# Second attention of a transformer kernel: the value products of a step in two halves of 256 columns

## The chip, the cores and the metric

The kernel runs on one core of a Trainium2 chip. The metric is the device time of one execution in microseconds (us): before the change the median of three runs is 2108.1, from 2099.98 to 2110.27. The core has five engines that run their own instruction streams and meet at semaphores: TensorE (PE) for matrix products, VectorE (DVE), ScalarE (ACT), GpSimd (POOL) and SyncE (SP), which here issues the DMAs. TensorE's products go to PSUM, which has eight banks of 512 columns.

## The reference

Six layers run over one sequence of 2048 rows with 128 features: a mixture of experts, a causal attention, the same mixture again, a second mixture, a second attention and that second mixture again. The change touches the second attention only, with 16 heads of 8 features and no mask:

```python
qkv = jnp.einsum('nsd,ed->nse', x, qkv_w) + qkv_b
qkv = qkv.reshape(N, S, H, 3, hd).transpose(3, 0, 2, 1, 4)
q, k, v = (qkv[0], qkv[1], qkv[2])
...
energy = jnp.einsum('nhqd,nhkd->nhqk', q, k)
attention = jax.nn.softmax(energy / jnp.sqrt(jnp.float32(hd)), axis=-1)
out = jnp.einsum('nhqk,nhkd->nhqd', attention, v)
out = out.transpose(0, 2, 1, 3).reshape(N, S, H * hd)
out = jnp.einsum('nsd,ed->nse', out, fc_w) + fc_b
```

Here S is 2048, H is 16 and hd is 8.

## The kernel before

The heads go in four groups of four (`HG`), the queries in four chunks of 512 columns (`QT`), which makes 16 tiles (`NT1`). A tile goes through the 16 blocks of 128 keys (`NB`): one block is one step (`step`, called from `attn1` on TensorE). The four heads of a group lie in four row groups of 32 partitions in the arrays `STK`.

The softmax subtracts each query's largest score. For that, TensorE computes every score twice: once for the maximum, with queries as rows (line 572, `max_unit`), and once for the exponential, with keys as rows (line 484, `scores`), where the maximum found is already an added row of the queries. The maxima of a tile are found while the tile before is computed: 64 products of 512 columns per tile, four in a step. Each goes to one of the banks 5, 6 and 7 in turn, VectorE reduces it along its row (line 1040), and a semaphore gives the bank back (`free_bank`, `mused`). The maxima of the very first tile, and a quarter of the second tile's, are found ahead of the steps (80 products).

A step's scores for the next key block are two parts of two heads each: part 0 (heads 0 and 1) in banks 0 and 1, part 1 (heads 2 and 3) in banks 2 and 3. ScalarE takes the exponential of each part in one instruction of 1024 columns (line 773). When both are done TensorE multiplies them by the values (line 497, `values`): four column groups of 32, one per head, each an f32 product that appears as two instructions, so 8 of 512 columns, summed over the tile's 16 steps in bank 4. Line numbers in the profile are those of the listing below.

TensorE's program is written out for all tiles, in this order within a step: scores part 0, maxima 0 and 1, scores part 1, values, maxima 2 and 3. Maximum number i of a step is that of head i of the group, so it lies in row group i. Three steps in a tile have more: at step 0 the values wait until VectorE has copied the sums of the tile before out of bank 4 (line 992, `oev`); after step 2 the copied sums are transposed (line 589) for VectorE's normalisation (lines 997 and 1000); at step 12 (`MAX_STEP`) the maxima found are transposed (`max_turn`, two filling products and a transpose, lines 565 and 583), VectorE splits them in two parts (lines 1053 and 1055), and SP sends them through memory into the query rows of the next tile (lines 262 and 269). In the last tile, and after step 12 of the tile before it, the steps have no maxima: these are 20 steps.

VectorE runs through the same turns in the same order (`span`), in a loop of two tiles; ScalarE runs a loop of 64 steps.

Of the kernel before, what the change touches and what calls it, by code (L numbers as in the profile page):

```python
# [47 lines left out]
def macaron(nc, a, out):  # L48
    nc.disable_value_cache = True
    ctx = ExitStack()  # L50
    with ctx:
# [147 lines left out]
        TURNS = NB * NQ + 2  # L199

        FIRST_MAX = [(n, i, b, h) for n, blocks in ((0, BPT), (1, 1)) for i in range(NQ) for b in range(blocks) for h in range(HG)]
        BURST, TURN_BURST = 16, 2
        FIRST_TURN = HG * BPT * NQ + NQ
        ATT0 = {"attn0": 1, "attn1": 0}
# [76 lines left out]
        def _(pe):  # L281
# [207 lines left out]
                                        skip_group_check=True)  # L489
                ins.then_inc(s[L]["qk"], 1)  # L490

            def values(L, hg, buf, kb, c0, first, last):

                for j in range(HG):
                    at = (kb * H + hg * HG + j) * (HD + 1)
                    m = min(VW, NB * H * (HD + 1) - at)
                    ins = pe.matmul(PS[j * VW:j * VW + m, 4, c0:QT], values_flat[:, at:at + m], prob[:, buf, j, 0:QT - c0],  # L497
                                    start=first, stop=last, skip_group_check=True)
                ins.then_inc(s[L]["pv"], 1)

            def attn0():
                L = "attn0"
                q = s[L]
                steps = [(hg, qt, kb) for hg in range(NHG) for qt, kb in CAUSAL]
                pe.wait_ge(s_mask, 2)
                pe.wait_ge(q["xe"], 2 * NQ)

                def later_stack(x):
                    hg, w, g = LATER[x]
                    pe.wait_ge(q["ye"], x)  # L510
                    if x > 0:
                        pe.wait_ge(q["ao"], LATER_AT[x][1] + 1)
                    expand(hg, w, g, 5, q["yp"])

                def unit_scores(u):
                    hg, qt, kb = steps[u // 2]
                    c0 = max(0, kb - BPT * qt) * P
                    if kb == 0 and u % 2 == 0 and hg == 1:
                        pe.wait_ge(q["ye"], (hg - 1) * 2 * NQ + 2 * (qt + 1))
                    if kb == 0 and u % 2 == 0 and hg == 2 and qt == 0:  # L520
                        pe.wait_ge(q["ye"], len(LATER))
                    if u >= 3:
                        pe.wait_ge(q["ex"], u - 2)
                    scores(L, hg, qt * QT + c0, kb, QT - c0, CBANK[u % 3], u % 2, kb >= BPT * qt)

                def turn_out(n):
                    pe.wait_ge(q["oev"], n + 1)
                    pe.wait_ge(q["ao"], n + 1)
                    if n < NQ:
                        pe.wait_ge(q["ye"], sum(1 for step, _ in LATER_AT if step < TURN_AT[n]))  # L530
                    for b in range(BPT):
                        ins = pe.transpose(PS[:, 5, b * P:(b + 1) * P], OS[:, b * P:(b + 1) * P], IDN[:, :])
                    ins.then_inc(q["ot"], 1)

                for u in range(3):
                    unit_scores(u)
                pe.wait_ge(q["one"], 1)
                for i, (hg, qt, kb) in enumerate(steps):
                    n = hg * NQ + qt
                    for u in (2 * i + 3, 2 * i + 4):  # L540
                        if u < 2 * len(steps):
                            unit_scores(u)
                    j = kb - BPT * qt
                    pe.wait_ge(q["ex"], 2 * i + 2)
                    if i == 0:
                        pe.wait_ge(q["vev"], NQ)
                    elif kb == 0:
                        pe.wait_ge(q["oev"], n)
                    values(L, hg, i % 3, kb, max(0, j) * P, kb == 0, j == BPT - 1)
                    if kb == TURN_STEP and n > 0:  # L550
                        turn_out(n - 1)
                    for x, (at, _) in enumerate(LATER_AT):
                        if at == i:
                            later_stack(x)
                turn_out(NT1 - 1)

            def attn1():
# [37 lines left out]
                def step(n, k, t, units, turning):  # L595

                    turn_at = 2 if units else 0
                    target, quarter = (n + 1, k // HG + 1) if k < MAX_STEP else (n + 2, 0)
                    following, kk = (n, k + 1) if k + 1 < NB else (n + 1, 0)

                    def unit(i):
                        if units:
                            max_unit(t + i + (1 if turning and i >= turn_at else 0), target, quarter, i, k % NQ)

                    def ahead(part):
                        if following == NT1:
                            return
                        if kk == 0 and part == 0:
                            pe.wait_ge(q["row"], DMA * MPARTS * (following + 1))
                        pe.wait_ge(q["ex"], 2 * NB * n + 2 * k + 1 + part)  # L610
                        tile_scores(following, kk, part)

                    ahead(0)
                    unit(0)
                    unit(1)
                    ahead(1)
                    if k == 0 and n > 0:
                        pe.wait_ge(q["oev"], n)
                    pe.wait_ge(q["ex"], 2 * NB * n + 2 * k + 2)
                    values(L, n // NQ, k % 2, k, 0, k == 0, k == NB - 1)  # L620
                    if turning:
                        max_turn(t + turn_at, n + 1)
                    unit(2)
                    unit(3)
                    return t + (4 if units else 0) + (1 if turning else 0)

                def has_units(n, k):
# [156 lines left out]
        def _(v):  # L784
# [247 lines left out]
            def attn1():  # L1032
# [31 lines left out]
                def span(n, base, t, ks, units):  # L1064

                    for k in ks:
                        if k == 0 and (not isinstance(n, int) or n > 0):
                            evacuate(L, n - 1, n * NB)
                        turning = k == MAX_STEP and units(k - 1)
                        if turning:  # L1070
                            max_tile((base, t), n + 1)
                        for i in range(NQ):
                            if turning and i == (2 if units(k) else 0):
                                max_parts((base, t), n + 1)
                                t += 1
                            if units(k):
                                max_unit((base, t), k // HG + 1 if k < MAX_STEP else 0, i, k % NQ)
                                t += 1
                        if k == TURN_STEP and (not isinstance(n, int) or n > 0):
                            turned((base, t), n - 1)  # L1080
                            t += 1
                    return t
# [164 lines left out]
```

## Time and profile before

| | |
|---|---|
| median of three runs | 2108.1 us |
| profiled execution | 2096.84 us |
| its span, first to last instruction | 2095.0 us |
| mean granted clock of TensorE | 0.916 |
| PE, PE weight loads, DVE, ACT, POOL busy | 88%, 47%, 71%, 64%, 5% |
| chain that ended last, by engine | PE 73%, DVE 17%, issue 4%, ACT 3% |

Busy shares are means over the whole span, and the six layers have different limits; the rows below are of the second attention, from about 1149.7 us on. A group in the costliest groups names its line, engine, operation, tiles and shape, then the busy time in us and the mean ns of one. The clock of TensorE is granted in tenths of full speed.

### The profile page before, as it was taken

How to read it: one execution, taken by the hardware profiler on the slowest of the kernel's cores; microseconds unless marked ns; L12 is line 12 of the kernel's file. 1: busy time of each engine (PE TensorE's matmuls, PEld its weight loads, DVE VectorE, ACT ScalarE, POOL GpSimd, SP SyncE). 2: the span in 40 equal slices, each digit the busy share in tenths (PEclk: the TensorE clock that was granted, in tenths of full speed). 3: DMA queues.
4: the chain of work that ended last, by engine and by line, in shares of the span. 5: the costliest groups of instructions: out<-in, count | busy, mean ns of one | idle time of the engine just before them, and what ended most of it. 6: DMA issues, size and time to landing. Idle time of an engine off the chain costs nothing.

```text
span 2095.0 us, 31619 instructions
## 1 busy us (share of the span) xinstructions
PE 1833.2 (88%) x10000; PEld 982.0 (47%) x10000; DVE 1496.4 (71%) x2654; ACT 1334.1 (64%) x1780; POOL 115.2 (5%) x143
## 2 busy tenths in 40 slices
PE   2999889999995999799979888888888888886998
PEld 2777633333334777677745222222222222224776
DVE  6988952200007888988878989779889899955887
ACT  1777745898892777645533777657667677784554
POOL 6000000000005000310000000000000000004000
PEclk9999975999996999889975999779889899997999
DMA  5000000000001000000000000000000000000000
GB/s 133 1 0 0 1 11 0 1 1 1 1 1 61 1 0 0 0 1 0 0 0 1 2 2 1 1 1 1 2 1 1 1 2 2 1 2 0 6 5 10
DMA packets 20455, 13.64 MB, mean 7 GB/s; under 512 B 6464, under 2 KB 17440, under 8 KB 20352
## 3 DMA queue, kind: packets, MB, share of 16 engines
q1 hardware_dynamic: 20352, 12.22, 2.1%
q8 instruction: 70, 1.15, 0.2%
q14 instruction: 33, 0.27, 0.0%
HBM read 10.90 MB, written 1.31 MB: 6 GB/s over the span
## 4 chain that ended last, share of the span: by engine, by line
PE 73%; DVE 17%; issue 4%; ACT 3%; DVEq 1%; DMA 1%; SPq 0%; ACTq 0%
PE PS L497 18%; PE PS L331 16%; PE PS L349 12%; PE PS L572 12%; DVE PM L1040 8%; PE PS L484 6%; DVE XN L823 3%; PE PS L398 2%; PE PS L488 1%; PE PS L338 1%; ACT SCR L764 1%; PE PS L420 1%; PE PS L309 1%; DVE ST L798 1%; PE PS L293 1%
## 5 line engine op out<-in xcount | busy, mean ns | idle before, releaser
L1040 DVE TENSOR_REDUCE PM<-PS 128x1 f32<-128x512 f32 x1024 | 638.7, 684 | 95.9 <-PE PS L572 89.1
L773 ACT ACTIVATE SCR<-PS 128x1024 f32<-128x1024 f32 x512 | 519.0, 1024 | 239.8 <-PE PS L484 239.8
L572 PE MATMUL PS<-STK,STK 32*128 32x512 f32 x1024 | 385.1, 534 | 98.0 <-DVE PM L1040 88.6
L497 PE MATMUL PS<-SCR,VA 128*32 128x512 f32 (+1 forms) x3328 | 452.9, 618 | 10.1 <-DVE OS L992 9.7
L484 PE MATMUL PS<-STK,STK 32*128 32x512 f32 (+1 forms) x1664 | 406.4, 506 | 9.1 <-ACT SCR L773 3.6
L331 PE MATMUL PS<-XS,WS 128*128 (+1 forms) x1536 | 398.4, 407 | 11.6 <-ACT XN L713 8.9
L572 PEld LDWEIGHTS PS<-STK,STK 32*128 32x128 f32 x1024 | 159.7, 199 | 445.3 <-DVE PM L1040 402.7
L699 ACT CAST HS<-XN 128x512 fp32r<-128x512 f32 x384 | 235.8, 618 | 181.6 <-DVE XN L898 181.6
L331 PEld LDWEIGHTS PS<-XS,WS 128*128 128x128 f32 x1536 | 298.1, 196 | 89.1 <-issue 16.4
L764 ACT ACTIVATE SCR<-PS 128x1024 f32<-128x1024 f32 (+3 forms) x320 | 262.1, 933 | 58.5 <-PE PS L488 44.1
L349 PE MATMUL PS<-HS,WS 128*128 128x512 f32 x1152 | 282.8, 390 | 7.3 <-DVE HS L902 7.3
L902 DVE TENSOR_TENSOR HS<-XN,HS 128x512 fp32r<-128x512 f32 x384 | 259.2, 689 | 16.3
L898 DVE TENSOR_TENSOR XN<-XN,PS 128x512 f32<-128x512 f32 x384 | 252.3, 683 | 3.6 <-ACT XN L713 3.3
L349 PEld LDWEIGHTS PS<-HS,WS 128*128 128x128 f32 x1152 | 215.6, 188 | 56.1 <-DVE HS L902 7.9
L484 PEld LDWEIGHTS PS<-STK,STK 32*128 32x128 f32 x1664 | 160.0, 191 | 144.7 <-ACT SCR L764 99.5
L713 ACT ACTIVATE XN<-PS,B 128x512 f32<-128x512 f32 x256 | 169.6, 685 | 0.4 <-PE PS L331 0.3
L992 DVE COPY OS<-PS 128x512 f32<-128x512 f32 x32 | 22.0, 687 | 186.0 <-PE PS L497 186.0
L497 PEld LDWEIGHTS PS<-SCR,VA 128*32 128x32 f32 x3328 | 67.2, 111 | 113.6 <-ACT SCR L773 50.9
L293 PE MATMUL PS<-IDN,XN 128*128 128x128 f32 x96 | 24.3, 406 | 85.1 <-DVE XN L823 85.1
L914 DVE TENSOR_TENSOR XN<-XN,PS 128x512 f32<-128x512 f32 x128 | 85.9, 687 | 16.3 <-PE PS L331 14.3
L1158 POOL TENSOR_TENSOR WS<-W,WS 128x512 fp32r<-128x512 f32 x64 | 73.4, 1147 | 5.1
L716 ACT ACTIVATE XN<-PS 128x512 f32<-128x512 f32 x128 | 69.2, 593 | 0.0
(130 smaller groups left out, 942.0 us busy)
## 6 DMA issues: line engine op xcount, KB each, us to landing
W<-in_L_ffn_w SPq DMA_DIRECT2D x16, 256.0 KB, 5.7
W<-in_L_ffn_W SPq DMA_DIRECT2D x8, 256.0 KB, 3.8
W<-in_L_ffn_W SPq DMA_DIRECT2D x8, 128.0 KB, 3.9
out<-X SPq DMA_DIRECT2D x4, 256.0 KB, 2.3
WA<-in_wa SPq DMA_DIRECT2D x2, 256.0 KB, 3.6
XN<-in_headspread SPq DMA_DIRECT2D x1, 512.0 KB, 3.5
STK<-max_rows SPq DMA_DIRECT2D x32, 8.0 KB
CON<-in_sel SPq DMA_DIRECT2D x1, 384.0 KB, 6.0
```

The source lines that it names most:

```text
L331: ins = pe.matmul(PS[:, 4 + c, :], wa[x][:, e, c * P:(c + 1) * P], XS[:, y, bass.ds(g * QT, QT)], start=(i == 0), stop=(i == 2))
L349: ins = pe.matmul(PS[:, 0, :], wb[x][:, e, c, :], HS[:, e % 2, c, y, :], start=(e == 0 and c == 0 and i == 0), stop=last)
L484: ins = pe.matmul(PS[:, bank + i, 0:width], STK[1][rows(j), hg, kb * P:(kb + 1) * P], STK[0][rows(j), hg, q0:q0 + width], start=True, stop ...
L497: ins = pe.matmul(PS[j * VW:j * VW + m, 4, c0:QT], values_flat[:, at:at + m], prob[:, buf, j, 0:QT - c0], start=first, stop=last, skip_gro ...
L572: pe.matmul(PS[:, 5 + turn % 3, :], STK[0][j, hg, q0:q0 + P], STK[1][j, hg, i * QT:(i + 1) * QT], start=True, stop=True).then_inc(q["mps"], 1)
L699: nc.scalar.copy(HS[:, e % 2, c, 0, :], raw[:, 4 - C + c, :]).then_inc(q["hi"], 1)
L713: nc.scalar.activation(raw[:, c, :], PS[:, 4 + c, :], ACT.Gelu, bias=B1[:, e, c:c + 1]).then_inc(q["raw"], 1)
L764: nc.scalar.activation(prob[:, i % 3, 2 * part:2 * part + 2, 0:w], PS[:, bank:bank + 2, 0:w], ACT.Exp, scale=SCALE0).then_inc(q["ex"], 1)
L773: nc.scalar.activation(prob[:, k % 2, 2 * part:2 * part + 2, :], PS[:, 2 * part:2 * part + 2, :], ACT.Exp, scale=SCALE1).then_inc(q["ex"], 1)
L898: v.tensor_tensor(h, h, PS[:, 2 + e % 2, :], ALU.mult).then_inc(q["gated"], 1)
L902: v.tensor_tensor(HS[:, e % 2, c, 1, :], raw[:, 4 - C + c, :], HS[:, e % 2, c, 0, :].bitcast(F32), ALU.subtract).then_inc(q["hid"], 1)
L1040: v.tensor_reduce(PM[:, (k % HG) * BPT + quarter, i:i + 1], PS[:, 5 + turn[1] % 3, :], AX_X, ALU.max).then_inc(q["mused"], 1)
```

## The change

The values of a step are computed in two halves of 256 columns (`half_values`). The first stands behind scores part 0 and two maxima, the second behind scores part 1 and two maxima. The maxima of a step are taken in the order of heads 2, 3, 0, 1 (`ORDER`), on VectorE alike. `values`, which the first attention still uses, leaves its semaphore to its caller.

```diff
--- before.py
+++ after.py
@@ -199,6 +199,7 @@
         TURNS = NB * NQ + 2
 
         FIRST_MAX = [(n, i, b, h) for n, blocks in ((0, BPT), (1, 1)) for i in range(NQ) for b in range(blocks) for h in range(HG)]
+        ORDER = (2, 3, 0, 1)
         BURST, TURN_BURST = 16, 2
         FIRST_TURN = HG * BPT * NQ + NQ
         ATT0 = {"attn0": 1, "attn1": 0}
@@ -489,14 +490,24 @@
                                         skip_group_check=True)
                 ins.then_inc(s[L]["qk"], 1)
 
-            def values(L, hg, buf, kb, c0, first, last):
+            def values(hg, buf, kb, c0, first, last):
 
                 for j in range(HG):
                     at = (kb * H + hg * HG + j) * (HD + 1)
                     m = min(VW, NB * H * (HD + 1) - at)
                     ins = pe.matmul(PS[j * VW:j * VW + m, 4, c0:QT], values_flat[:, at:at + m], prob[:, buf, j, 0:QT - c0],
                                     start=first, stop=last, skip_group_check=True)
-                ins.then_inc(s[L]["pv"], 1)
+                return ins
+
+            def half_values(hg, buf, kb, half):
+                c0 = half * QT // 2
+                for j in range(HG):
+                    at = (kb * H + hg * HG + j) * (HD + 1)
+                    m = min(VW, NB * H * (HD + 1) - at)
+                    ins = pe.matmul(PS[j * VW:j * VW + m, 4, c0:c0 + QT // 2], values_flat[:, at:at + m],
+                                    prob[:, buf, j, c0:c0 + QT // 2], start=(kb == 0 and half == 0), stop=(kb == NB - 1),
+                                    skip_group_check=True)
+                return ins
 
             def attn0():
                 L = "attn0"
@@ -546,7 +557,7 @@
                         pe.wait_ge(q["vev"], NQ)
                     elif kb == 0:
                         pe.wait_ge(q["oev"], n)
-                    values(L, hg, i % 3, kb, max(0, j) * P, kb == 0, j == BPT - 1)
+                    values(hg, i % 3, kb, max(0, j) * P, kb == 0, j == BPT - 1).then_inc(q["pv"], 1)
                     if kb == TURN_STEP and n > 0:
                         turn_out(n - 1)
                     for x, (at, _) in enumerate(LATER_AT):
@@ -600,7 +611,7 @@
 
                     def unit(i):
                         if units:
-                            max_unit(t + i + (1 if turning and i >= turn_at else 0), target, quarter, i, k % NQ)
+                            max_unit(t + i + (1 if turning and i >= turn_at else 0), target, quarter, ORDER[i], k % NQ)
 
                     def ahead(part):
                         if following == NT1:
@@ -613,15 +624,16 @@
                     ahead(0)
                     unit(0)
                     unit(1)
-                    ahead(1)
                     if k == 0 and n > 0:
                         pe.wait_ge(q["oev"], n)
                     pe.wait_ge(q["ex"], 2 * NB * n + 2 * k + 2)
-                    values(L, n // NQ, k % 2, k, 0, k == 0, k == NB - 1)
+                    half_values(n // NQ, k % 2, k, 0)
                     if turning:
                         max_turn(t + turn_at, n + 1)
+                    ahead(1)
                     unit(2)
                     unit(3)
+                    half_values(n // NQ, k % 2, k, 1).then_inc(q["pv"], 1)
                     return t + (4 if units else 0) + (1 if turning else 0)
 
                 def has_units(n, k):
@@ -1074,7 +1086,7 @@
                                 max_parts((base, t), n + 1)
                                 t += 1
                             if units(k):
-                                max_unit((base, t), k // HG + 1 if k < MAX_STEP else 0, i, k % NQ)
+                                max_unit((base, t), k // HG + 1 if k < MAX_STEP else 0, ORDER[i], k % NQ)
                                 t += 1
                         if k == TURN_STEP and (not isinstance(n, int) or n > 0):
                             turned((base, t), n - 1)
```

TensorE, second attention, one step in the middle of a tile, before: `STK_49,STK_50` are scores, `STK_50,STK_49` the products for the maxima, `SCR,VA` the values.

```order
L572 MATMUL PS<-STK_50,STK_49 128x512 [waits attn1_mused] x2
L484 MATMUL PS<-STK_49,STK_50 128x512 [waits attn1_ex]
L484 MATMUL PS<-STK_49,STK_50 128x512
L572 MATMUL PS<-STK_50,STK_49 128x512 [waits attn1_mused] x2
L484 MATMUL PS<-STK_49,STK_50 128x512 [waits attn1_ex]
L484 MATMUL PS<-STK_49,STK_50 128x512
L497 MATMUL PS<-SCR,VA 32x512 [waits attn1_ex]
L497 MATMUL PS<-SCR,VA 32x512 x3
```

The same place after the change:

```order
L485 MATMUL PS<-STK_49,STK_50 128x512 [waits attn1_ex]
L485 MATMUL PS<-STK_49,STK_50 128x512
L583 MATMUL PS<-STK_50,STK_49 128x512 [waits attn1_mused] x2
L507 MATMUL PS<-SCR,VA 32x256 [waits attn1_ex]
L507 MATMUL PS<-SCR,VA 32x256 x3
L485 MATMUL PS<-STK_49,STK_50 128x512 [waits attn1_ex]
L485 MATMUL PS<-STK_49,STK_50 128x512
L583 MATMUL PS<-STK_50,STK_49 128x512 [waits attn1_mused] x2
L507 MATMUL PS<-SCR,VA 32x256 x4
```

The second scores now stand behind the first half of the values, and each half stands behind two maxima; the second half waits for nothing.

TensorE, step 12 of a tile, where the maxima found (`MX`) are transposed, before:

```order
L484 MATMUL PS<-STK_49,STK_50 128x512 [waits attn1_ex]
L484 MATMUL PS<-STK_49,STK_50 128x512
L497 MATMUL PS<-SCR,VA 32x512 [waits attn1_ex]
L497 MATMUL PS<-SCR,VA 32x512 x3
L565 MATMUL PS<-MASK 128x512 [waits attn1_mused,attn1_mx]
L565 MATMUL PS<-MASK 128x512
L583 MATMUL PS<-IDN,MX 16x128
L572 MATMUL PS<-STK_50,STK_49 128x512 [waits attn1_mused] x2
```

The same place after the change:

```order
L507 MATMUL PS<-SCR,VA 32x256 [waits attn1_ex]
L507 MATMUL PS<-SCR,VA 32x256 x3
L576 MATMUL PS<-MASK 128x512 [waits attn1_mused,attn1_mx]
L576 MATMUL PS<-MASK 128x512
L594 MATMUL PS<-IDN,MX 16x128
L485 MATMUL PS<-STK_49,STK_50 128x512 [waits attn1_ex]
L485 MATMUL PS<-STK_49,STK_50 128x512
L583 MATMUL PS<-STK_50,STK_49 128x512 [waits attn1_mused] x2
L507 MATMUL PS<-SCR,VA 32x256 x4
```

The transposition has moved ahead of the second scores; it stands behind half of the step's values, and the other half is behind the maxima after it.

## Rows read from the trace of the kernel before

**Rows 1.** The page's costliest groups, the row maxima

```profile
L1040 DVE TENSOR_REDUCE PM<-PS 128x1 f32<-128x512 f32 x1024 | 638.7, 684 | 95.9 <-PE PS L572 89.1
```

**Rows 2.** Stretches: length, busy time of PE, PEld, DVE, ACT, POOL, then PEclk

```profile
1149.70:1861.80 712.10, 606.78 (x3897) 192.42 (x3901) 614.29 (x1031) 489.12 (x480) 0.00 (x0) 0.93 0.01 1
...
1350.00:1360.00 10.00, 9.16 (x41) 2.49 (x37) 5.72 (x10) 4.62 (x6) 0.00 (x0) 0.50 0.00 0
```

**Rows 3.** Timeline, one step at full clock: start, duration, engine, line [idle before]

```profile
1223.35 0.50 PE L572 MATMUL PS<-STK,STK 32*128 32x512 f32 x2
...
1223.88 2.49 DVE L1040 TENSOR_REDUCE PM<-PS 128x1 f32<-128x512 f32 x4 [0.23 <-PE PS L572]
1223.96 1.02 ACT L773 ACTIVATE SCR<-PS 128x1024 f32<-128x1024 f32 x1 [0.45 <-PE PS L484]
...
1224.63 0.50 PE L572 MATMUL PS<-STK,STK 32*128 32x512 f32 x1 [0.43 <-DVE PM L1040]
...
1224.63 0.49 PE L484 MATMUL PS<-STK,STK 32*128 32x512 f32 x2
...
1225.06 1.07 PE L497 MATMUL PS<-SCR,VA 128*32 128x512 f32 x8
...
1226.06 0.50 PE L572 MATMUL PS<-STK,STK 32*128 32x512 f32 x2
```

**Rows 4.** Timeline of TensorE, first attention, diagonal blocks at the full clock

```profile
579.03 0.64 PE L497 MATMUL PS<-SCR,VA 128*32 128x256 f32 x8
579.60 0.51 PE L484 MATMUL PS<-STK,STK 32*128 32x512 f32 x4
580.04 0.43 PE L497 MATMUL PS<-SCR,VA 128*32 128x128 f32 x8
```

**Rows 5.** Timeline of TensorE at the half clock: first attention, then second

```profile
318.77 1.08 PE L497 MATMUL PS<-SCR,VA 128*32 128x256 f32 x8
319.79 0.79 PE L398 MATMUL PS<-HI,EX 32*128 32x512 f32 x1
...
1354.47 0.79 PE L572 MATMUL PS<-STK,STK 32*128 32x512 f32 x2
...
1356.05 0.79 PE L572 MATMUL PS<-STK,STK 32*128 32x512 f32 x1 [0.35 <-DVE PM L1040]
...
1356.77 1.94 PE L497 MATMUL PS<-SCR,VA 128*32 128x512 f32 x8
1358.64 0.79 PE L572 MATMUL PS<-STK,STK 32*128 32x512 f32 x2
```

**Rows 6.** Timeline at a tile's start: the copy out, the values behind it

```profile
1334.59 0.68 DVE L992 COPY OS<-PS 128x512 f32<-128x512 f32 x1
...
1335.33 1.93 PE L497 MATMUL PS<-SCR,VA 128*32 128x512 f32 x8 [0.70 <-DVE OS L992]
```

**Rows 7.** Timeline of SP's queue: the first, second and fifteenth sending of maxima

```profile
1187.12 0.33 SPq L262 DMA_DIRECT2D max_rows<-MS  x1
...
1232.94 0.32 SPq L262 DMA_DIRECT2D max_rows<-MS  x1
...
1861.78 0.31 SPq L262 DMA_DIRECT2D max_rows<-MS  x1
```

**Rows 8.** Timeline of VectorE around step 12 and around the normalisation

```profile
1229.29 1.29 DVE L1040 TENSOR_REDUCE PM<-PS 128x1 f32<-128x512 f32 x2 [0.21 <-PE PS L572]
...
1233.15 2.49 DVE L1040 TENSOR_REDUCE PM<-PS 128x1 f32<-128x512 f32 x4 [0.23 <-DVE MS L1055]
...
1250.14 1.29 DVE L1040 TENSOR_REDUCE PM<-PS 128x1 f32<-128x512 f32 x2 [0.22 <-PE PS L572]
...
1252.74 3.68 DVE L1040 TENSOR_REDUCE PM<-PS 128x1 f32<-128x512 f32 x6 [0.46 <-issue]
```

**Rows 9.** Timeline of ScalarE, steps without maxima

```profile
1878.66 3.77 ACT L773 ACTIVATE SCR<-PS 128x1024 f32<-128x1024 f32 x4 [0.19 <-PE PS L484]
1882.60 1.94 ACT L773 ACTIVATE SCR<-PS 128x1024 f32<-128x1024 f32 x2 [0.17 <-PE PS L484]
```

## The prediction, made before the changed kernel was run

> **What bounds the kernel now.** I read the page's costliest groups first, then the stretch of the second attention in the table of stretches, then one step in the order of time. A maxima product is called M0 to M3 by its place in a step, the two pairs of scores S0 and S1, the value products V.
>
> The largest group of VectorE is the 1024 row maxima, all in the second attention [rows 1]. In the stretch that holds 944 of them (the other 80 come ahead of it) VectorE is busy 614.3 of 712.1 us, more than ScalarE and about as long as TensorE, whose granted clock averages 0.93 [rows 2]. So two engines are close to full, and neither is full: the reason is a loop through both.
>
> The step shows it [rows 3]. M2 and M3 start at 1223.35. The first reduction starts at 1223.88, 0.53 later. Three PSUM banks carry the maxima, so M1 of the step waits until that first reduction has given its bank back, at 1224.63, 0.75 after it began; the row says that TensorE sat idle 0.43 for it. V follows at 1225.06, 0.43 on, and M2 and M3 of the next period at 1226.06, 1.00 on. The loop is 0.53 + 0.75 + 0.43 + 1.00 = 2.71 us. VectorE's four reductions in a row take 2.49 with a mean of 0.68 for one [rows 1, 3], so one follows another in (2.49 - 0.68) / 3 = 0.60; six in 3.68 give the same [rows 8]. Four need 2.40, so VectorE waits 0.31 in each step, because all four maxima come within a stretch and then a block of values of 1.00 lies in front of the next.
>
> A tile of 16 steps takes 45.82 (1187.12 to 1232.94) at the full clock and 48.19 in the mean of 14 [rows 7]. The difference, 2.37 x 14 = 33 us, is what stretches at the half clock cost (granted 0.50, the level of 1.2 GHz): there a step lasts 1354.47 to 1358.64 = 4.17, so 33 / 1.46 = 23 of the steps ran so [rows 2, 5].
>
> **The change part by part.**
>
> *Values in halves.* A step has 16 products of 256 columns in place of 8 of 512. The first attention has such blocks on its causal diagonal: 8 products of 256 columns from 579.03 to 579.60 = 0.57 at the full clock, and 318.77 to 319.79 = 1.02 at the half clock [rows 4, 5]. Against 1.00 and 1.87 for a whole block [rows 3, 5], two halves cost 0.14 and 0.17 more per step.
>
> These rows hold the change between row tiles (scores) and column tiles (values), of which a step now has four, not two. The Trainium skill (TensorEngine Tiling (Array Packing), Key Properties) says that changing the tiling mode drains the engine, which speaks against the change; by that rule alone each further pair of changes costs a drain. The 0.14 is this price as the trace has it. The bound above it is that a half costs a whole block, 1.00; the one below is half a block, 0.50. I take 0.57, the row of the same shape between the same neighbours.
>
> *Maxima and scores side by side.* With the new order 2, 3, 0, 1 the maxima of heads 2 and 3 go out behind S0 (heads 0 and 1), and those of heads 0 and 1 behind S1. All four products of a group then lie in different row groups. Four scores in different row groups take 579.60 to 580.04 = 0.44 to the next values [rows 4], as two do now (0.43). Before, M0 had to run behind S0 in its own row group.
>
> *The new step at the full clock.* TensorE needs 2 x (0.43 + 0.57) = 2.00, VectorE 4 x 0.60 = 2.40, ScalarE about 4 exponentials in 3.77 for two steps, so 1.89 [rows 9]. VectorE is the largest; does it now stay fed? The second maximum of a pair starts when the maximum three before it has been reduced, 0.75 after that reduction began. The next pair's first maximum starts 0.43 + 0.57 = 1.00 later, and its result can be read 0.53 after that: 0.75 + 1.53 = 2.28 after the start of reduction i. It is reduction i + 4, due at 4 x 0.60 = 2.40. It is there 0.12 early. The waited one itself is there at 0.75 + 0.53 = 1.28 and due at 1.80. So VectorE runs without a gap, a step is 2.40 and TensorE idles 0.2 twice. The waiting maximum holds back, in TensorE's order, its half of the values and the next scores; those scores have ScalarE's slack of 0.5 per step. The first half still waits for both exponentials of the step, so it begins no sooner than V did: the halves help VectorE's supply, not ScalarE's.
>
> *At the half clock* TensorE is the bound: 2 x (0.72 + 1.02) = 3.48 for 4.17, with 0.72 from S1 (1356.05) to V (1356.77) [rows 5]. The bank comes back 1.58 after a maximum started there (1354.47 to 1356.05), under the 1.74 of a half step.
>
> *A tile.* VectorE's sum: 64 x 0.60 = 38.4; the copy of the output, 0.68 [rows 6]; the step with the maxima's transposition, 3.86 for four reductions, so 1.46 more; the normalisation, 2.60 for two, so 1.40 more [rows 8]. Together 41.94 against 45.82: 3.88 per tile, and 944 / 64 = 14.75 tiles make 57 us. At the tile's start the first half waits for that copy as V does today (0.70 idle, [rows 6]); by the chain above the half goes out 0.77 late, and the next maximum reaches VectorE 0.04 late, so that wait is now hidden by two reductions. The maxima's transposition moves ahead of S1, behind the first half only; VectorE reaches the parts of the maxima no later, and the DMAs behind them (two per tile on SP's queue) get their data no later in the step, with three steps of 2.40 until the next tile's first scores need them.
>
> *The slow stretches.* If as many steps stay at the half clock, each costs 1.08 rather than 1.46 over a full one: 8 us back. If none does: 33. The longest begins at a tile's start: behind the wait of 0.70 for the copy the block of values takes 1.93 [rows 6], and a wait of 0.43 for a bank came just ahead. TensorE's idling there gets a little shorter (0.2 and 0.77); I take 15.
>
> *The end.* The last 20 steps have no maxima. Now they go at ScalarE's pace, (1882.60 - 1878.66) / 2 = 1.97 [rows 9]. In the new order S1 stands behind the first half, which waits for the exponential of the step before: 0.57 + 0.61 from scores to exponential + 1.02 for it [rows 3] + 0.07 to the release = 2.27. That is 0.30 x 20 = 6 us lost.
>
> Sum: 57 + 15 - 6 = 66. The profiled execution took 2096.84 (span 2095.0), so its like would take 2031. The median shown is 2108.1, 11 above; 2108 - 66 = 2042 is my prediction. Its own range goes from 50 (as many slow steps, and 0.04 more per step for waits that do not meet exactly: 57 + 8 - 6 - 9) to 84 (no slow step): 2024 to 2058.
>
> **Rivals.**
>
> *The halves cost more than the row.* TensorE has 0.2 per half to spare, so a half may grow from 0.57 to 0.77 for nothing; beyond that TensorE is the bound. At 0.87, 0.30 above the row, the step is 2.60: 0.11 x 236 = 26, with 8 from slow steps and 12 lost at the end, 22 gained: 2086. For it: twice as many changes of tiling. Against it: the rows of that shape.
>
> *Reductions don't follow at 0.60.* If one takes its 0.68 whenever it is fed from alternating pairs, four need 2.72 and nothing is won but 8 in slow steps, less 6: 2106. For it: the group's mean. Against it: four and six in a row.
>
> *The clock, which ends on the other side.* TensorE's wait for a bank comes twice per step instead of once, and its dense block of 1.00 is cut in two. The trace has the clock fall to half at a tile's start, after idling [rows 6]. If the new rhythm keeps it low, a tile is 41.94 + 16 x 1.08 f for a share f of steps; it is slower than 48.19 beyond f = 0.36. At f = 0.5 a tile takes 50.6: 2.4 x 14.75 + 6 = 41 more, 2149. For it: the falls today. Against it: the same products lie in 2.40 instead of 2.71, and the single idle times are halved. The Trainium skill (TensorE: Matmul & The Clock Gate, A second HAM failure mode: psum-queue depth-cycling) tells of a kernel whose short idling between groups of products made the clock swing between its levels; that is this rival.
>
> **How the numbers follow.** Forecast 0.77, dearer halves 0.13, slower reductions 0.04, the clock 0.06. The first two are faster by more than 0.5% (10.5 us, about what a measurement of this kernel can tell from no change), less a little for the edge of the second: 0.89 faster, 0.05 within, 0.06 slower. The range 2012 to 2084 holds the forecast's own and most of the dearer halves; its low end lies a little under the fastest run shown (2099.98) less 84.
>
> **What would show it.** Right: steps of 2.40 at the full clock with no gap between reductions; maxima that wait about 0.2 on TensorE, each second one; half blocks of 0.57; tiles of 42; end steps of 2.27. Wrong: VectorE idle in front of reductions at the full clock, half blocks above 0.77, or many more stretches at the half clock. The forecast fails if VectorE's gaps stay, whatever closes the loop then.

## The result and the profile after

The changed kernel takes 2001.96 us (median of 10 runs, 1999.64 to 2004.2), the kernel before 2110.31 (10 runs, 2099.98 to 2126.57): a ratio of the means of 0.9479, 95% interval 0.9455 to 0.9503. Ratios here and below leave out runs more than 1.5% above the fastest of the same kernel. It is faster by 108 us, where 66 was forecast, and lies below the low end of the range, 2012. The profiled execution takes 2002.05 us, its span is 2000.2, and TensorE's granted clock is 0.936 in the mean.

The page's costliest groups, to be read beside [rows 1] (line 1052 is the old 1040, line 583 the old 572; line 507 is the halves):

```profile
L1052 DVE TENSOR_REDUCE PM<-PS 128x1 f32<-128x512 f32 x1024 | 620.0, 682 | 16.2 <-PE PS L583 11.2
...
L583 PE MATMUL PS<-STK,STK 32*128 32x512 f32 x1024 | 382.9, 515 | 9.1 <-DVE PM L1052 3.9
...
L507 PE MATMUL PS<-SCR,VA 128*32 128x256 f32 (+2 forms) x4096 | 327.1, 391 | 12.4 <-DVE OS L1004 9.7
```

VectorE sat idle in front of its maxima for 95.9 us in all before, and for 16.2 now. The same stretch in both kernels, from the second to the last sending of maxima (14 tiles), in the table of stretches (length; busy time of PE, PEld, DVE, ACT, POOL; PEclk; DMA share; GB/s); first before:

```profile
1187.10:1861.80 674.70, 575.93 (x3684) 182.65 (x3688) 582.32 (x978) 460.70 (x452) 0.00 (x0) 0.93 0.01 1
```

And after:

```profile
1183.70:1762.60 578.90, 564.03 (x5479) 241.79 (x5478) 563.93 (x978) 461.47 (x452) 0.00 (x0) 1.00 0.01 2
```

VectorE is busy for 563.93 of 578.90 us: it is the bound now, and TensorE never leaves the full clock there. Two half steps in the timeline, beside [rows 3] (start, duration, engine, line):

```profile
1229.88 3.67 DVE L1052 TENSOR_REDUCE PM<-PS 128x1 f32<-128x512 f32 x6
...
1230.42 0.50 PE L485 MATMUL PS<-STK,STK 32*128 32x512 f32 x2
...
1230.42 0.69 PE L583 MATMUL PS<-STK,STK 32*128 32x512 f32 x2
...
1231.04 0.64 PE L507 MATMUL PS<-SCR,VA 128*32 128x256 f32 x8
1231.61 0.50 PE L485 MATMUL PS<-STK,STK 32*128 32x512 f32 x2
```

From scores to scores it is 1231.61 - 1230.42 = 1.19, so a step takes 2.38. The half block takes 0.57 (1231.04 to 1231.61), and the reductions run on without a gap, six in 3.67. The two maxima of the pair span 0.69 where one alone takes 0.50: the second starts 0.19 behind the first, on a bank it waited for, and the first is still running meanwhile. That is why the profile shows no idle time there.

SP's queue gives the tiles, beside [rows 7]:

```profile
1183.70 0.33 SPq L263 DMA_DIRECT2D max_rows<-MS  x1
...
1224.88 0.32 SPq L263 DMA_DIRECT2D max_rows<-MS  x1
...
1266.57 0.31 SPq L263 DMA_DIRECT2D max_rows<-MS  x1
...
1762.63 0.31 SPq L263 DMA_DIRECT2D max_rows<-MS  x1
```

Tiles last 41.18 and 41.69 in turn, and (1762.63 - 1183.70) / 14 = 41.35 in the mean. Before, tiles at the full clock alternate too: 45.82 to the second sending of [rows 7], then 46.31 to the next one:

```profile
1279.25 0.31 SPq L262 DMA_DIRECT2D max_rows<-MS  x1
```

With the stretches at the half clock the mean was 48.19. The two profiled spans differ by 94.8, and the landmarks share it out:

| part of the span | before | after | difference |
|---|---|---|---|
| up to the first sending of maxima | 1137.26 | 1138.30 | +1.0 |
| first to second sending | 49.86 | 45.40 | -4.5 |
| 14 tiles | 674.66 | 578.93 | -95.7 |
| last sending to last copy (lines 992, 1004) | 37.6 | 42.0 | +4.4 |
| the rest | 195.6 | 195.6 | 0 |

Of the 95.7, about 65 come from the shorter tile at the full clock and about 31 from stretches at the half clock that are gone. This split is an estimate: before the change, seven tiles of 45.8, six of 46.3 and a last one of 45.2 would take 643.5 at the full clock. The clock fell five times in those 14 tiles, each time just behind the wait for the copy at a tile's start. The medians differ by 13.5 us more than the profiled executions, because the profiled one of before (2096.84) lies that far below its kernel's median. The changed kernel's granted clock is between 0.934 and 0.939 in all of its runs in this comparison; the old one's went from 0.878 to 0.930 in the seven runs beside the first experiments. So the 13.5 lie with the old kernel, whose runs differ in how long they stay at the half clock; in which part of the program is not shown, as only one of them has a trace.

### The profile page after: what moved, and what is told of

Same layout as the page of the kernel before. It is cut to its first block, busy times and chain, and to the rows that moved or that the text cites. A ratio compares the mean times of both kernels' runs of the same rounds, so it can differ in the third digit from the quotient of the medians.

```text
span 2000.2 us, 35715 instructions
## 1 busy us (share of the span) xinstructions
PE 1828.5 (91%) x12048; PEld 1048.9 (52%) x12048; DVE 1476.8 (74%) x2654; ACT 1337.5 (67%) x1780; POOL 115.0 (6%) x143
## 4 chain that ended last, share of the span: by engine, by line
PE 57%; DVE 24%; issue 14%; ACT 3%; DVEq 1%; SPq 0%; DMA 0%; ACTq 0%
PE PS L332 16%; DVE PM L1052 14%; PE PS L350 13%; PE PS L498 7%; PE PS L485 6%; DVE XN L835 3%; PE PS L583 2%; PE PS L507 2%; PE PS L399 2%; PE PS L489 1%; PE PS L339 1%; ACT SCR L785 1%; ACT SCR L776 1%; PE PS L421 1%; PE PS L310 1%
## 5 line engine op out<-in xcount | busy, mean ns | idle before, releaser
L1052 DVE TENSOR_REDUCE PM<-PS 128x1 f32<-128x512 f32 x1024 | 620.0, 682 | 16.2 <-PE PS L583 11.2
L485 PE MATMUL PS<-STK,STK 32*128 32x512 f32 (+1 forms) x1664 | 397.7, 491 | 6.4 <-ACT SCR L776 3.5
L507 PE MATMUL PS<-SCR,VA 128*32 128x256 f32 (+2 forms) x4096 | 327.1, 391 | 12.4 <-DVE OS L1004 9.7
L485 PEld LDWEIGHTS PS<-STK,STK 32*128 32x128 f32 x1664 | 156.2, 186 | 324.6 <-issue 194.9
L914 DVE TENSOR_TENSOR HS<-XN,HS 128x512 fp32r<-128x512 f32 x384 | 259.1, 689 | 16.2
L583 PEld LDWEIGHTS PS<-STK,STK 32*128 32x128 f32 x1024 | 190.0, 189 | 48.3 <-issue 19.4
L498 PE MATMUL PS<-SCR,VA 128*32 128x512 f32 (+3 forms) x1280 | 160.4, 575 | 0.0
L507 PEld LDWEIGHTS PS<-SCR,VA 128*32 128x32 f32 (+3 forms) x4096 | 80.7, 108 | 139.5 <-issue 72.6
```

What stands on the lines that cost most here:

```text
L485: ins = pe.matmul(PS[:, bank + i, 0:width], STK[1][rows(j), hg, kb * P:(kb + 1) * P], STK[0][rows(j), hg, q0:q0 + width], start=True, stop ...
L507: ins = pe.matmul(PS[j * VW:j * VW + m, 4, c0:c0 + QT // 2], values_flat[:, at:at + m], prob[:, buf, j, c0:c0 + QT // 2], start=(kb == 0 a ...
L583: pe.matmul(PS[:, 5 + turn % 3, :], STK[0][j, hg, q0:q0 + P], STK[1][j, hg, i * QT:(i + 1) * QT], start=True, stop=True).then_inc(q["mps"], 1)
L914: v.tensor_tensor(HS[:, e % 2, c, 1, :], raw[:, 4 - C + c, :], HS[:, e % 2, c, 0, :].bitcast(F32), ALU.subtract).then_inc(q["hid"], 1)
L1052: v.tensor_reduce(PM[:, (k % HG) * BPT + quarter, i:i + 1], PS[:, 5 + turn[1] % 3, :], AX_X, ALU.max).then_inc(q["mused"], 1)
```

## The experiments

**The theory** after the result: the step became shorter because each pair of maxima has half a block of values behind it, which keeps VectorE fed; and the half clock went because most of TensorE's waits went. **The rivals:** the order of the heads, which puts four products side by side, makes the gain; or the halves alone do it; and for the clock, that the wait at a tile's start alone, or that of each step, makes it fall.

Beside the first four experiments the kernel before took 2073 to 2159 us in seven runs, so I read the tiles from the profiles and not only the medians. Part of such spread lies ahead of the second attention: in three of the profiles below (the kernels with the filled wait, with the longer wait, and with ScalarE's copy alone) the first sending of maxima comes at 1126.9 to 1127.9, in all the others at 1137.3 to 1141.3. In these three the granted clock from 320 to 360 us, in the first attention, is 0.81 or 0.82, in the others 0.50.

**The values as one block, everything else as in the changed kernel:**

```diff
-                    half_values(n // NQ, k % 2, k, 0)
...
                     unit(2)
                     unit(3)
-                    half_values(n // NQ, k % 2, k, 1).then_inc(q["pv"], 1)
+                    values(n // NQ, k % 2, k, 0, k == 0, k == NB - 1).then_inc(q["pv"], 1)
```

> The changed kernel's places for scores and maxima (heads 2, 3 behind the first scores, heads 0, 1 behind the second), but the values again as one block of 512 columns behind all of them. Theory (the gain comes from VectorE being fed evenly, which needs the values cut in two between the pairs): the second pair of maxima stands right behind the first, its second product waits for a bank, the loop through both engines is again 0.53 + 0.75 + 0.43 + 1.00 = 2.71 us per step, VectorE waits 0.3 per step, stretches at the half clock come back: 2100 to 2125. Rival (it is the four products side by side in four row groups, 0.36 less per step for TensorE, that count): steps of about 2.4, 2000 to 2040.

Measured: 2098.1 us (2090.26 to 2126.48), ratio 1.0048 (0.9877 to 1.0219): no gain shows, and the median lies just under what I expected. The timeline of one step:

```profile
1223.93 0.50 PE L583 MATMUL PS<-STK,STK 32*128 32x512 f32 x2
...
1224.50 2.48 DVE L1051 TENSOR_REDUCE PM<-PS 128x1 f32<-128x512 f32 x4 [0.26 <-PE PS L583]
1225.24 0.50 PE L583 MATMUL PS<-STK,STK 32*128 32x512 f32 x1 [0.46 <-DVE PM L1051]
1225.67 1.07 PE L498 MATMUL PS<-SCR,VA 128*32 128x512 f32 x8
1226.67 0.50 PE L485 MATMUL PS<-STK,STK 32*128 32x512 f32 x2
```

The old loop is back, with the last maximum in the place of the old M1: 0.57 + 0.74 + 0.43 + 1.00 = 2.74 per step, with 0.46 of idle TensorE and 0.26 of idle VectorE. The mean granted clock is 0.914 again, and two of its 14 tiles, of 58.8 and 69.0, ran largely at the half clock. Without the cut the order of the heads wins nothing; that rival falls.

**The old order of the heads with the halves:**

```diff
-        ORDER = (2, 3, 0, 1)
+        ORDER = (0, 1, 2, 3)
```

> The changed kernel with the maxima in the old order of heads 0, 1, 2, 3, so that each pair of maxima lies in the row groups of the scores just ahead of it. Theory: maxima and scores of a pair run one behind the other, 0.36 later, a half step of TensorE is 0.36 + 0.43 + 0.57 = 1.36 and a step 2.72, TensorE is the bound and hardly idles, so the clock stays at full: tiles of about 46, 2060 to 2075; with stretches at the half clock, about 2110. Rival (the halves alone do it): 2000 to 2012.

Measured: 2025.48 us (2015.0 to 2027.55), between the two expectations. The timeline of a half step:

```profile
1230.67 0.50 PE L485 MATMUL PS<-STK,STK 32*128 32x512 f32 x2
1231.00 0.39 PE L583 MATMUL PS<-STK,STK 32*128 32x512 f32 x2
...
1231.33 0.64 PE L507 MATMUL PS<-SCR,VA 128*32 128x256 f32 x8
1231.90 0.50 PE L485 MATMUL PS<-STK,STK 32*128 32x512 f32 x2
```

The maxima do run behind the scores, 0.33 later, but the values follow another 0.33 later and not 0.43: a half step is 1.23, not 1.36. I had added the full 0.43. Probably that holds only where the last products start together with the loads of their weights; here the loads begin at 1230.78, ahead of the products at 1231.00. TensorE is the bound at 2.46 to 2.5, and tiles take 42.8 and 43.3. So the halves bring most of the shorter tile (about 46.0 at the full clock to 43.0 in the mean) and the order of the heads the rest (to 41.35), about 1.7 x 14 = 24 us, which is the distance of the medians.

**The kernel before with its wait at a tile's start filled:**

```diff
                     if k == 0 and n > 0:
+                        if units:
+                            free_bank(t + 2)
+                            burst(5 + (t + 2) % 3, 3)
                         pe.wait_ge(q["oev"], n)
```

> The kernel before, with three filling products of 512 columns (bf16, the kind it has at the maxima's transposition) in a free maxima bank at the start of each tile, where TensorE waits for the copy of the sums. Theory on the clock, first form (the clock falls because of the wait of 0.7 at a tile's start): no stretch at the half clock is left, all tiles take 45.8, 2062 to 2075. Second form (the wait of 0.43 in each step is as much to blame): stretches remain, 2090 to 2115. Either way steps stay at 2.71.

Measured: 2069.4 us (2056.96 to 2070.26), where the old kernel on the same chip had a median of 2120.6 with runs down to 2072.95; the ratio of 0.9909 (0.9789 to 1.0029) does not tell a gain from none. The traces do: the stretch of 14 tiles takes 645.70 us where it took 674.70 before, 29 less. All four runs have a mean granted clock of 0.937 to 0.944, above every run of the old kernel beside them (0.878 to 0.930). That stretch, and a tile's start in the timeline of TensorE:

```profile
1176.20:1821.90 645.70, 553.61 (x3726) 177.60 (x3730) 581.46 (x979) 460.67 (x452) 0.00 (x0) 1.00 0.01 2
```

```profile
1231.29 0.49 PE L572 MATMUL PS<-STK,STK 32*128 32x512 f32 x1 [0.42 <-DVE PM L1043]
...
1231.89 0.82 PE L565 MATMUL PS<-MASK 128*128 128x512 bf16 x3
1232.64 1.07 PE L497 MATMUL PS<-SCR,VA 128*32 128x512 f32 x8
```

The granted clock is 1.00 throughout (0.93 in the kernel before), each tile takes 46.0 or 46.4, and the wait of 0.42 in each step is still there. So in this trace the waits in the steps alone do not bring the clock down; together with the unfilled wait at the tile's start they do, at five of 14 starts. The filling takes the wait away and adds products in one, and no run separates the two.

**The changed kernel with a longer wait at a tile's start:**

```diff
                         for i in range(NQ):
+                            if i == 2 and k == 0 and (not isinstance(n, int) or n > 0):
+                                evacuate(L, n - 1, n * NB)
```

with the same call removed from ahead of that loop.

> The changed kernel with VectorE's copy of the sums behind the first two reductions of the new tile instead of ahead of them, so that the first half of the values, and the scores and maxima behind it, wait 1.2 longer at each tile's start. Without a change of the clock: VectorE is empty for about 1.24 per tile, 15 tiles, 2002 + 19 = 2021. If a longer wait at a tile's start alone makes the clock fall: stretches at the half clock as before the change, 33 to 46 more, 2050 to 2070.

Measured: 2057.55 us (2054.28 to 2068.47). The stretch, and the timeline of TensorE behind the wait:

```profile
1172.70:1818.50 645.80, 615.06 (x5479) 241.58 (x5478) 571.52 (x979) 461.30 (x452) 0.00 (x0) 0.87 0.01 2
```

```profile
1227.92 0.64 PE L507 MATMUL PS<-SCR,VA 128*32 128x256 f32 x8 [1.90 <-DVE OS L1004]
...
1228.93 0.64 PE L507 MATMUL PS<-SCR,VA 128*32 128x256 f32 x8
...
1230.52 1.08 PE L507 MATMUL PS<-SCR,VA 128*32 128x256 f32 x8
```

The wait grew from 0.69 to 1.90, and within three half steps the half block takes 1.08 for 0.64: the clock has fallen. It falls so behind each of the 14 waits in this stretch, for 2 to 45 us, and is 0.87 over the whole. The stretch takes 66.9 more than the changed kernel's, of which 14 x 1.21 = 17 are the longer waits themselves; the medians differ by 56. So the halves do not keep the clock up by themselves: it also takes short waits at the tiles' starts.

**What the changed kernel still loses, and a faster one.** At the end the steps without maxima have become longer, and VectorE is the bound elsewhere. The first edit keeps the old order where there are no maxima:

```diff
+                    if not units and not turning:
+                        ahead(1)
...
+                        values(n // NQ, k % 2, k, 0, k == 0, k == NB - 1).then_inc(q["pv"], 1)
+                        return t
```

> The changed kernel, but the steps without maxima (20 at the end) keep the old order: both pairs of scores, then one block of values. Theory (there the halves only lengthen the chain from the exponential over the first half to the next scores): these steps go back from about 2.2 to 1.97 us, 4 to 5 us less than the changed kernel, 1996 to 1999. Rival (the end is longer for another reason, such as the row of maxima that arrives by DMA): 2001 to 2003.

Measured: 1998.68 us (1987.6 to 2000.61). The timeline of ScalarE at the end, first the changed kernel, then this one, beside [rows 9]:

```profile
1771.38 2.02 ACT L785 ACTIVATE SCR<-PS 128x1024 f32<-128x1024 f32 x2 [0.45 <-PE PS L485]
1773.57 2.03 ACT L785 ACTIVATE SCR<-PS 128x1024 f32<-128x1024 f32 x2 [0.16 <-PE PS L485]
```

```profile
1777.55 3.77 ACT L792 ACTIVATE SCR<-PS 128x1024 f32<-128x1024 f32 x4 [0.57 <-PE PS L485]
1781.50 3.77 ACT L792 ACTIVATE SCR<-PS 128x1024 f32<-128x1024 f32 x4 [0.19 <-PE PS L485]
```

A step takes 2.19 there in the changed kernel (2.27 was forecast) and 3.95 / 2 = 1.98 with the old order. From the last sending to the last copy it is 38.0 and not 42.0. The reason given for the longer end holds, though the medians differ by only 3 us and the runs of the two kernels overlap.

The second moves the scores back ahead of the half:

```diff
                     unit(1)
+                    ahead(1)
...
-                    ahead(1)
                     unit(2)
```

> The changed kernel with the second pair of scores back ahead of the first half of the values, as it stood ahead of the values before: the halves and the two pairs of maxima stay apart. Theory (what counts is that each pair of maxima has a half block behind it): VectorE stays fed, steps of 2.40 to 2.45, and the end is shorter by 4, 1997 to 2015. Rival (the four products in four row groups are needed on both sides of the half): TensorE's order costs 0.36 + 0.43 in one half and the waits no longer meet, 2.63 per step by the sum with serial products, about 2050.

Measured: 2021.16 us (2019.02 to 2022.7); tiles of 42.6 and 43.1. The timeline of TensorE in a step:

```profile
1241.30 0.77 PE L583 MATMUL PS<-STK,STK 32*128 32x512 f32 x2
1241.64 0.67 PE L485 MATMUL PS<-STK,STK 32*128 32x512 f32 x2
1242.24 0.64 PE L507 MATMUL PS<-SCR,VA 128*32 128x256 f32 x8
1242.81 0.50 PE L583 MATMUL PS<-STK,STK 32*128 32x512 f32 x2
1243.24 0.64 PE L507 MATMUL PS<-SCR,VA 128*32 128x256 f32 x8
```

The first half now starts 0.94 behind its maxima and the second 0.43 behind its own: 0.94 + 0.57 + 0.43 + 0.57 = 2.51 per step, TensorE's. Neither expectation met it: the serial scores cost less than the sum with 2.63 had it, and too much for 2.45. To split the scores as well as the values was right.

The third moves the copy of a tile's sums to ScalarE:

```diff
+                        if k % NB == 0 and k > 0:
+                            act.wait_ge(q["pv"], k)
+                            nc.scalar.copy(OS[:, :], PS[:, 4, :]).then_inc(q["oev"], 1)
```

> The changed kernel with the copy of a tile's sums out of bank 4 on ScalarE (written out for all steps, behind the second exponential of a tile's first step) instead of VectorE, all but the last one. Theory (VectorE is now the bound in every step): each of the 15 copies taken from it gives its 0.60 back, tiles of 40.75 for 41.35, 9 us, about 1993. Rival (TensorE's chain at a tile's start is the bound there, and the copy stands in it on either engine): 2000 to 2004.

Measured: 2001.85 us (1996.57 to 2006.9), no gain in the whole. Yet the tiles shrank, to 40.7 and 41.2, by 0.50 each, 7.0 in 14 tiles: VectorE is the bound. The profiled execution, the slowest of the six with 2006.9, shows what ate it, most of it at the end, in the timeline of TensorE and in the stretch behind it:

```profile
1754.89 1.07 PE L507 MATMUL PS<-SCR,VA 128*32 128x256 f32 x8 [0.60 <-ACT OS L787]
```

```profile
1756.73:1806.00 49.27, 49.27 (x284) 14.20 (x284) 0.55 (x2) 28.68 (x28) 0.00 (x0) 0.50 0.00 1
```

Behind the last tile's wait the half block takes 1.07, and the clock stays at 0.50 for the rest of the attention: from the last sending to the last copy it is 62.3 instead of 42.0. Three of the six runs took 2005.0 to 2006.9 at a mean granted clock of 0.929, the other three 1996.6 to 1998.7 at 0.935 to 0.937, so the fall may not come in every run; only one has a trace.

> Both at once: old order in the steps without maxima, and ScalarE's copy. If each is worth what the two single kernels show, the sum: about 13 less than the changed kernel, 1988 to 1990.

Measured: 2001.89 us (1994.73 to 2005.62). Here the end is fast, but in the profiled execution the time between the first two sendings is 55.4 instead of 45.4. TensorE had waited 2.55 behind its first scores for ScalarE (1.20 in the changed kernel), and the clock fell to half:

```profile
1153.87 1.28 ACT L790 ACT_TABLE_LOAD   x1 [15.63 <-PE PS L485]
1156.33 0.49 PE L485 MATMUL PS<-STK,STK 32*128 32x512 f32 x2 [2.55 <-ACT SCR L790]
```

ScalarE's written-out program loads the exponential's table only when the first scores are there; with the loop it is loaded 15 us ahead of them. So I expected the sum of the two and missed a new wait at the start. The wait of 2.55 is in the kernel with the copy alone, too. There the clock was back after about 3 us and not 27, and the time between the first two sendings is 47.2.

The last kernel has both edits, and measures against these two waits:

```diff
+                    nc.scalar.activation(R2[:, :], R1[:, :], ACT.Exp)
                     for k in range(NB * NT1):
...
                         if k == 0 and n > 0:
+                            free_bank(t)
+                            burst(5 + t % 3, 2)
                             pe.wait_ge(q["oev"], n)
```

> ScalarE's copy and the old order in the steps without maxima, as in the two-in-one kernel before it, and two measures against the half clock where that kernel lost it: ScalarE's table for the exponential is called for ahead of the first step (one small exponential), so that TensorE waits about 1.3 and not 2.6 behind the first scores, and two filling products stand at the start of the last tile. Theory (the two single edits were worth 6.7 in the tiles and 4 at the end, and falls of the clock at the two ends ate them): no stretch at the half clock between the first step and the last, about 12 less than the changed kernel, 1988 to 1993. Rival (the falls come at random, whatever TensorE waits for): 1995 to 2005.

> The changed kernel itself, on the same chip as the other: 2000 to 2004, tiles of 41.2 and 41.65 in turn.

Measured: 1993.56 us (1991.34 to 1994.88, six runs) against 2002.11 (2000.04 to 2003.31, six runs) for the changed kernel on the same chip: 8.5 us less, no run in common. From the first sending of maxima to the second it is 45.5, tiles are 40.7 and 41.2, the granted clock is 1.00 from the first step to the last, and the end runs at 1.98 per step. This version beats both kernels. The table's place brings the difference to the kernel with both edits, 45.5 for 55.4 in the profiles; what the filling products at the end add is not shown, as that kernel's last tile started without a fall of the clock already. The median lies just above what I expected, and 4 above the 1989 or so of the two edits' sum: between the two profiles on this chip, the 14 tiles take 7.0 less, not the 9 expected of the copy, the end 3.5 less, and the part up to the first sending 1.5 more.

## Why the prediction was right or wrong

**The bound and the loop: right.** The loop of 2.71 through both engines is gone, and comes back when the values are one block (first experiment).

**The halves' price: right.** 0.57 was taken from a row of the first attention, and 0.57 was measured; 1.08 was the duration at the half clock, as in [rows 5]. The drain between tilings that the Trainium skill warns of (TensorEngine Tiling (Array Packing), Key Properties) would be within it: the trace fits the rule, with 0.14 more per step for two halves than for one block, though no run separates a drain from other costs of a block. TensorE had that to spare.

**The step of 2.40, VectorE-bound: right**, 2.38 measured. At the half clock the step is 2 x 1.74 = 3.48, as forecast, by rows of the fourth experiment, where half blocks begin 1.74 apart:

```profile
1232.26 1.08 PE L507 MATMUL PS<-SCR,VA 128*32 128x256 f32 x8
...
1234.00 1.08 PE L507 MATMUL PS<-SCR,VA 128*32 128x256 f32 x8
```

**The tile: mechanism right, term mis-sized.** 41.94 was forecast, 41.35 measured in the mean. The copy holds VectorE for 0.60 and not 0.68. The step with the transposition costs 1.28 more and not 1.46, as the parts no longer wait for TensorE. And the 1.40 for the normalisation came from a row that ends in 0.46 of issue time [rows 8], which is the turn of VectorE's loop over two tiles: only every second tile pays it, hence 41.18 and 41.69. The sum set this longer tile against 45.82, the shorter of the two before. Like for like a tile became 4.6 shorter and not 3.88, about 10 us in 14 tiles.

**The slow stretches: the step that failed.** I took 15 us for them, of 8 to 33, because TensorE's waits seemed only to be cut in two, "0.2 twice", and a little shorter at a tile's start. None was left in the 14 tiles after: about 31 us (the 33 came from the shorter tile), and with the medians some 13 more. The waits of TensorE, longest total first, in the 14 tiles before (engine, line, what for; total us, times, longest):

```profile
PE PS L572 <- DVE PM L1040: 82.8, 200, 0.5
PE PS L497 <- DVE OS L992: 9.7, 14, 0.7
```

And after:

```profile
PE PS L507 <- DVE OS L1004: 9.3, 14, 0.7
PE PS L583 <- DVE PM L1052: 3.1, 6, 0.5
```

The wait of each step did not become two short ones. In the profile it vanished, because the waiting maximum lies beneath the other of its pair, which runs 0.50. The tile's start kept its wait:

```profile
1233.47 0.68 DVE L1004 COPY OS<-PS 128x512 f32<-128x512 f32 x1
...
1234.20 0.64 PE L507 MATMUL PS<-SCR,VA 128*32 128x256 f32 x8 [0.69 <-DVE OS L1004]
```

In the kernel before, a step's wait of 0.43 stood one product ahead of that (the wait of 0.70 in [rows 6]):

```profile
1334.13 0.50 PE L572 MATMUL PS<-STK,STK 32*128 32x512 f32 x1 [0.43 <-DVE PM L1040]
```

To fill the one (third experiment) or to drop the other (the change) kept the clock up; to lengthen the remaining one brought it down (fourth). The length of one wait does not decide it alone: a wait of 1.20 ahead of the changed kernel's steps left the clock up, one of 0.60 in the last tile of the kernel with ScalarE's copy did not. What does stays open. I should have drawn the products' own durations, not only their starts, before I called the 0.2 idle time.

**The end: right in kind**, 6 forecast, 4.4 measured; a step is 2.19 and not 2.27.

**The base: mis-set.** The sum was made against 2096.84 and then moved to 2108 without saying what the 11 us were. They are most likely the half clock again. Of the old kernel's runs beside the first experiments, one of 2109.75 us had a mean granted clock of 0.907 and one of 2098.0 had 0.916: by their spans and clocks the slower one spent some 40 us more at the half clock, worth 14 us at the 1.46 that a step of 4.17 loses there (an estimate), where 12 were measured. So a forecast that the stretches go had to add these 11 to the gain. With 31 and 11 in place of the 15, the sum would have been 57 + 42 - 6 = 93, or 2015 from 2108, within the range but still 13 above the result; the tiles' 10 are most of that.

**The rivals.** Dearer halves (2086) and reductions at their full 0.68 (2106) did not show. The clock, which was to end on the other side, turned out to be the part that gave more than forecast. The Trainium skill's account of short idling that makes the clock swing (TensorE: Matmul & The Clock Gate, A second HAM failure mode: psum-queue depth-cycling) fits the kernel before rather than the changed one: there waits of 0.4 to 0.7 us went with stretches at the half clock. It does not fit the third experiment, whose steps wait 0.42 each at a granted clock of 1.00.

## What to carry to other kernels

Where two engines feed one another through a few PSUM banks, look at how the work lies in a step, not only at how much: the same products in two groups, each with a block of other work behind it, took a loop of 2.71 us down to the busier engine's 2.38. Count what a wait at the wrong place costs at TensorE's half clock before you count the wait itself: filling one wait of 0.7 per tile made 14 tiles 29 us shorter here by itself, by the traces. And a cut that helps the steps with such a loop can lengthen those without it, so leave these as they were.

## What the runs showed of the hardware

- Waits of TensorE of 0.42 and 0.70 with one product between them went with a fall to 1.2 GHz at five of 14 tile starts; 0.69 alone, as after the change, did not in 14 tiles, and 1.90 did in all 14 (granted 0.87 over the stretch).
- The same wait of 2.55 at the start of the steps brought the clock to 0.50 for about 3 us in one kernel's trace and for about 27 in another's.
- Once fallen, the clock stayed at 0.50 for 49.27 us in the kernel with ScalarE's copy, with TensorE busy for all of them by the profile.
- A product in the row group of the one ahead of it starts 0.33 later, and the values follow 0.33 after that, where 0.43 pass when it starts afresh.
- Four f32 products of 256 columns in four column groups take 0.57 to what follows, 0.14 more per pair of halves than one block of 512, with the change of tiling on both sides.
